# A mixture-of-experts kernel on one core: VectorE's routing written with fewer instructions, and the loops over the experts written out

## The chip, the cores and the metric

The kernel runs on one core of a Trainium2 chip. A core has five engines with instruction streams of their own: TensorE (PE, and PEld for its weight loads), VectorE (DVE), ScalarE (ACT), GpSimd (POOL) and SyncE (SP, which here only starts transfers). They wait for each other through semaphores. The metric is the device time of one execution in microseconds (us); smaller is better.

## The reference, cut to what matters

4096 tokens of 256 numbers come from a small projection chosen by each row's subject. A gate scores 64 experts for each token, the best six are kept, each token goes through its six experts, and a shared branch is added.

```python
y = einsum('bct,bcd->bdt', x, weights[subjects]) + bias[subjects]   # tokens xf (4096, 256)
scores = softmax(xf @ gate_w.T)                  # (4096, 64)
gate_vals, idx = top_k(scores, 6)
pos = running count of tokens in the expert, in the order of the tokens
buf[expert, pos] = token                         # kept where pos < CAPACITY = 128
h = silu(xe @ w1.T) * (xe @ w3.T); ye = h @ w2.T # per expert, 128 rows, 176 inner columns
routed = sum over the six of ye * gate_val
z = (silu(xf @ sw1.T) * (xf @ sw3.T)) @ sw2.T    # shared branch, 352 inner columns
out = x + routed + z
```

## The kernel before, in words

The 4096 tokens are 32 tiles of 128 rows, in 8 groups of 4 tiles (512 tokens). The order of the work is written out by hand: each engine has its own list, and semaphores named `..._done` tie them together.

**Routing.** A `body` treats two groups, `first` and `second`, and there are four bodies (b = 0 to 3), all written out. PE multiplies the token rows with the projection (`rows`), transposes them (`turn_rows`) and makes the gate's `logits` of a group in PSUM. DVE takes the row maximum and subtracts it (`shifted_logits`, L745 to L755), finds the best eight of each row and marks the best six (`choose`, L757 to L769; two columns of a huge number fill two of the eight places). POOL sums the marks of a group (`carry_of`), and PE turns marks into the running position of each token in its expert (`positions`, L1102). DVE makes a slot number from it (`slots_of`, L780), sorts the six slots of each token out and splits them into expert and position (`codes_of`, L790), and writes both as one-hot rows (`one_hot_exp`, `one_hot_pos`, L803 to L821), which PE multiplies into a table of token numbers per expert and position (`table_of`). ACT takes the exponentials of two groups (`exp_of`, L577), DVE sums them (`sums_of`, L771) and POOL divides (`scores_of`). Inside the body these steps run one group or two late, in the order of DVE's list `body` (L873). After the last body a tail finishes groups 5 to 7 (L943 to L954), and `indices` (L930) copies the table out. Only then can POOL gather the first rows of the experts.

ACT needs a table for the exponential and another one for the SiLU of the shared branch, and loads each (`load_table`, L536) before its use in every body.

**Experts.** For each of the 64 experts POOL gathers 128 token rows by index (L500), PE transposes them, multiplies with w1 and w3 (`up`, L1233) and w2 (`down_e`, L1251), and POOL adds the result to an accumulator in memory (L516). ACT rounds weights and rows to a short form, DVE makes the remainders (`left_of_w`, L917). Pieces of the shared branch (L1137, L1153) stand between the experts on PE. Experts 0 to 7 are written out; 8 to 55 are two passes of a loop of 24 on PE (L1274), ACT (L701) and DVE (L1011), with counts held in registers; POOL has a loop of eight experts (L526) and SP one of four (L354). The last eight are written out again.

**End.** The accumulators are read back and added to the shared branch and x, and the output is stored.

Of the kernel before, what the change touches and what calls it, by code (L numbers as in the profile page):

```python
# [4 lines left out]

# [8 lines left out]
E, TOPK, INTER, CAP = 64, 6, 176, 128  # L14
SINTER = 2 * INTER
P = 128
# [4 lines left out]
GT = 4  # L21
# [22 lines left out]
UNCHOSEN = 64 * 128  # L44
# [3 lines left out]
HALF_CAP = CAP / 2 - 0.5  # L48
# [22 lines left out]
def build_adaln_moe(nc, x, subj, table, gate_t, w13_t, w2_t, sw13_t, sw2_t, out):  # L71
# [4 lines left out]
    with ctx:  # L76
# [62 lines left out]
        slot1 = sb("slot1", [P, GT, E], F32)  # L139
        slotv = sb("slotv", [P, GT, E], F32)  # L140
        s8 = sb("s8", [P, GT, 8], F32)
        pos_h = sb("pos_h", [P, GT, 8, 2], F16)
        exp_h = sb("exp_h", [P, GT, 8, 2], F16)
# [44 lines left out]
        iota_p = sb("iota_p", [P, 1], F32)  # L188
        warm = sb("warm", [P, 1], F32)
# [28 lines left out]
        for name in (  # L218
# [4 lines left out]
            "rowmax_done", "shift_done", "key_done", "top8_done", "left_done", "chosen_done", "pair_done", "gsum_done",  # L223
            "carry_done", "exp_done", "esum_done", "warm_done", "recip_done", "score_done", "p_stored",
            "pos_done", "slot1_done", "slotv_done", "s8_done", "exp_code_done", "code_done",
# [69 lines left out]
        def _(sp):  # L295
# [93 lines left out]
        def _(pool):  # L389
# [3 lines left out]
            nc.gpsimd.memset(earlier[:, :], 1.0)  # L393
            nc.gpsimd.memset(mark[:, :], -float(UNCHOSEN))
            nc.gpsimd.memset(ones[:, :], 1.0)
# [26 lines left out]
            nc.gpsimd.iota(slot0[:, :], [[CAP, E]], base=UNCHOSEN + CAP, channel_multiplier=0,  # L422
                           allow_small_or_imprecise_dtypes=True)
            nc.gpsimd.iota(iota_e[:, :], [[CAP, E]], base=CAP, channel_multiplier=0,
                           allow_small_or_imprecise_dtypes=True)
            nc.gpsimd.iota(iota_c[:, :], [[1, P]], base=0, channel_multiplier=0,
# [99 lines left out]
            with pool.Fori(1, E // XS - 1) as it:  # L526
# [8 lines left out]
        def _(act):  # L535
# [6 lines left out]
            load_table(ACT.Exp, 0)  # L542
# [158 lines left out]
            with act.Fori(0, LOOPED // PER_LB) as it:  # L701
# [29 lines left out]
        def _(dve):  # L731
# [5 lines left out]
            nc.vector.tensor_tensor(row_base[:, :], block_row[:, :], iota_p[:, :], ALU.add).then_inc(s["row_base_done"], 1)  # L737
            dve.wait_ge(s["subj_in"], SPT * 16)
# [6 lines left out]
            def shifted_logits(g, par, b):  # L745
# [584 lines left out]
```

## Time and profile before

| | |
|---|---|
| median of 3 runs | 397.25 us (395.94 to 397.41) |
| profiled execution | 398.18 us; its span from first to last instruction 396.4 us |
| busy in the span | PE 324.5, PEld 291.9, DVE 283.5, ACT 201.0, POOL 236.4 us |
| mean granted TensorE clock | 0.944 of full speed |
| memory traffic | 87.86 MB, 222 GB/s mean |

The profile is of one execution. A row of a timeline gives start, duration, engine, line of the kernel, output and input; in brackets stands how long the engine had been idle before, and what ended that. Times in a timeline are us from the first instruction of the span. Rows with x4 are four instructions in succession. The span falls into the routing (0 to about 112 us), the experts (to about 351 us) and the end.

### The profile page before, as it was taken

How to read it: one execution, taken by the hardware profiler on the slowest of the kernel's cores; microseconds unless marked ns; L12 is line 12 of the kernel's file. 1: busy time of each engine (PE TensorE's matmuls, PEld its weight loads, DVE VectorE, ACT ScalarE, POOL GpSimd, SP SyncE). 2: the span in 40 equal slices, each digit the busy share in tenths (PEclk: the TensorE clock that was granted, in tenths of full speed). 3: DMA queues.
4: the chain of work that ended last, by engine and by line, in shares of the span. 5: the costliest groups of instructions: out<-in, count | busy, mean ns of one | idle time of the engine just before them, and what ended most of it. 6: DMA issues, size and time to landing. Idle time of an engine off the chain costs nothing. (4 is left out here: it accounts for less than half of the span.)

```text
span 396.4 us, 8641 instructions
## 1 busy us (share of the span) xinstructions
PE 324.5 (82%) x2259; PEld 291.9 (74%) x2259; DVE 283.5 (72%) x853; ACT 201.0 (51%) x472; POOL 236.4 (60%) x218
## 2 busy tenths in 40 slices
PE   0678888773857999999999996999999997899640
PEld 0567886762756988888889985999889996789540
DVE  0086879999974686777777863677877867844884
ACT  1356477667253655556466652565566645532300
POOL 5786837524145576878877875577887777660000
PEclk9999989698667999999999999999999999999995
DMA  5499847860564789899999987699999989759997
GB/s 192 120 335 314 272 161 235 270 230 10 152 194 123 172 198 266 214 246 236 217 237 249 257 224 162 181 237 245 217 228 250 246 211 276 150 59 297 349 365 266
DMA packets 63780, 87.86 MB, mean 222 GB/s; under 512 B 9632, under 2 KB 47232, under 8 KB 63744
## 3 DMA queue, kind: packets, MB, share of 16 engines
q1 hardware_dynamic: 50432, 66.45, 53.1%
q0 software_dynamic: 13312, 21.00, 27.0%
q8 instruction: 14, 0.23, 0.2%
q14 instruction: 22, 0.18, 0.2%
HBM read 60.95 MB, written 26.48 MB: 221 GB/s over the span
## 5 line engine op out<-in xcount | busy, mean ns | idle before, releaser
L516 POOL DMA_INDIRECT acc_dram<-front,wi x64 | 105.5, 1648 | 44.3 <-ACT front L679 12.5
L500 POOL DMA_INDIRECT back<-rows_dram,ri x56 | 62.3, 1112 | 19.5 <-issue 14.3
L917 DVE TENSOR_TENSOR ylo<-w,yhi 128x352 fp32r<-128x352 f32 x128 | 66.4, 520 | 5.1 <-ACT yhi L651 4.9
L1251 PE MATMUL bank<-w,front 88*128 88x256 f32 x256 | 65.9, 379 | 2.0 <-issue 1.4
L1137 PE MATMUL bank<-yhi,sw13hi 128*128 128x256 f32 (+1 forms) x192 | 57.3, 298 | 5.4 <-DVE hf L829 5.1
L1233 PE MATMUL bank<-yhi 128*128 128x352 f32 x128 | 51.0, 399 | 6.3 <-DVE ylo L917 6.3
L1137 PE MATMUL bank<-yhi,sw13lo 128*128 128x256 f32 (+1 forms) x192 | 56.2, 292 | 0.0
L1137 PE MATMUL bank<-ylo,sw13hi 128*128 128x256 f32 (+1 forms) x192 | 56.0, 291 | 0.0
L651 ACT CAST yhi<-w 128x704 fp32r<-128x704 f32 x64 | 50.6, 792 | 0.0
L1251 PEld LDWEIGHTS bank<-w,front 88*128 88x128 f32 x256 | 45.1, 189 | 5.9 <-issue 2.4
L679 ACT COPY front<-bank 128x256 f32<-128x256 f32 x64 | 23.8, 372 | 47.7 <-PE bank L1251 36.0
L590 ACT ACTIVATE sg<-bank 128x256 f32<-128x256 f32 (+1 forms) x48 | 18.2, 381 | 50.6 <-PE bank L1137 50.6
L829 DVE TENSOR_TENSOR hf<-sg,bank 128x256 f32<-128x256 f32 (+1 forms) x48 | 20.1, 418 | 32.3 <-ACT sg L590 29.2
L1233 PE MATMUL bank<-ylo,yhi 128*128 128x352 f32 x128 | 41.9, 327 | 0.0
L1233 PE MATMUL bank<-yhi,ylo 128*128 128x352 f32 x128 | 41.8, 326 | 0.0
L1137 PEld LDWEIGHTS bank<-yhi,sw13hi 128*128 128x128 f32 (+1 forms) x192 | 36.7, 191 | 6.4 <-issue 5.6
L409 POOL DMA_INDIRECT wblk<-table,sel_row x32 | 34.3, 1071 | 11.5 <-issue 8.2
L983 DVE COPY front<-bank 88x256 f32<-88x256 f32 x64 | 26.6, 415 | 18.0 <-PE bank L1242 14.2
L1137 PEld LDWEIGHTS bank<-ylo,sw13hi 128*128 128x128 f32 (+1 forms) x192 | 36.8, 192 | 0.0
L1137 PEld LDWEIGHTS bank<-yhi,sw13lo 128*128 128x128 f32 (+1 forms) x192 | 36.8, 192 | 0.0
L1233 PEld LDWEIGHTS bank<-yhi 128*128 128x128 f32 x128 | 24.4, 191 | 13.3 <-DVE ylo L917 11.2
L674 ACT ACTIVATE front<-bank 128x176 f32<-128x176 f32 x64 | 20.3, 317 | 24.2 <-PE bank L1233 23.3
(116 smaller groups left out, 738.3 us busy)
## 6 DMA issues: line engine op xcount, KB each, us to landing
w<-w_t SPq DMA_DIRECT2D x64, 352.0 KB
w<-w_t SPq DMA_DIRECT2D x64, 176.0 KB
acc_dram<-zeros SPq DMA_DIRECT2D x15, 512.0 KB, 6.6
x_all<-x SPq DMA_DIRECT2D x8, 512.0 KB, 6.0
rows_dram<-front SPq DMA_DIRECT2D x8, 512.0 KB, 3.3
out<-x_all SPq DMA_DIRECT2D x8, 512.0 KB, 6.2
back<-acc_dram SPq DMA_DIRECT2D x6, 512.0 KB, 7.3
y_all<-acc_dram SPq DMA_DIRECT2D x6, 512.0 KB, 7.8
```

Source lines behind the costliest of these rows:

```text
L409: pool.indirect_dma_start(wblk[:, g % WRING, q, :], None, table, bass.IndirectOffsetOnAxis(sel_row[:, g * GT + q:g * GT + q + 1], 0), boun ...
L500: pool.indirect_dma_start(xe[:, slot, :], None, rows_dram, bass.IndirectOffsetOnAxis(index, 0), bounds_check=N - 1, oob_is_err=False).then ...
L516: pool.indirect_dma_start(acc_dram[a], bass.IndirectOffsetOnAxis(wi[:, slot, 0:1], 0), ey[:, slot, :], None, bounds_check=N + CAP - 1, oob ...
L651: nc.scalar.copy(w13hi[slot % 2], w13[:, slot, :, :]).then_inc(s["whi_done"], 1)
L674: nc.scalar.activation(eg[:, slot % 2, :], h_ps[:, 0:INTER], ACT.Silu).then_inc(s["eg_done"], 1)
L679: nc.scalar.copy(ey[:, slot, :], ey_ps).then_inc(s["eyrow_done"], 1)
L829: nc.vector.tensor_tensor(hf[0:m, u % 2, :], sg[0:m, u % 2, :], unit_ps[u % 2][0:m, 1, :], ALU.mult).then_inc(s["hf_done"], 1)
L917: nc.vector.tensor_tensor(w13lo[slot % 2][:, k, :], w13[:, slot, k, :], w13hi[slot % 2].bitcast(F32)[:, k, :], ALU.subtract).then_inc(s["w ...
L983: nc.vector.tensor_copy(ehT[0:IH, slot % 2, :, :], ehT_ps).then_inc(s["ehT_done"], 1)
L1137: last = mm(unit_ps[u % 2][0:m, w, :], wt[:, k, cols], y[:, k, bass.ds(slot * GTOK + (u % 2) * HTOK, HTOK)], start=(n == 0), stop=(n == 3 ...
L1233: last = mm(h_ps, xt[i][:, k, :], wt[i][:, k, :], start=(n == 0), stop=(n == 3 * KD - 1))
L1251: last = mm(ey_ps, ehT[0:IH, slot % 2, k, :], w2[:, slot, k, :], start=(k == 0), stop=(k == 1))
```

## The change

1. `shifted_logits`: one subtraction over four tiles and one floor over them become four instructions, each of which subtracts the tile's own maximum and applies the floor.
2. `choose`: the mark is a comparison with a constant instead of one between two tiles.
3. `slots_of`: the test against the capacity is gone. Positions now count in steps of 1/32, so that a token beyond the 128 places still has a number of its own in the expert's range and matches no column of the one-hot rows. The constants follow (`earlier`, `ones`, `mark`, `slot0`, `iota_e`, `iota_c`, and `step_p` for the count of empty places).
4. `sums_of`: the sums come from ACT, whose exponentials are now eight instructions with an accumulator output.
5. `codes_of` works on six columns instead of eight, and the second of its two steps loses an addition.
6. One-hots: in the bodies one instruction for the four tiles of a group; in the tail one for each tile, as before.
7. ACT loads a table only where the kind of function really changes.
8. PE's `logits` and `positions` wait for `key_done` where they waited for `shift_done`.
9. The loops over the experts on all five engines are written out (`Fori` becomes `for`), with constants for registers.

```diff
-HALF_CAP = CAP / 2 - 0.5
+STEP = 1 / 32
+HALF_CAP = CAP / 2 - STEP
...
-            with sp.Fori(1, E // SLOTS - 1) as it:
+            for it in range(1, E // SLOTS - 1):
...
-            with pool.Fori(1, E // XS - 1) as it:
+            for it in range(1, E // XS - 1):
...
-                load_table(ACT.Exp, b * 2 + 1)
-                act.wait_ge(s["key_done"], b * 2 + 2)
+                if 0 < b <= EARLY:
+                    load_table(ACT.Exp, next(tables))
                 wait(act, s["score_done"], b)
-                nc.scalar.activation(exps[:, :, :, :], key[:, :, :, 0:E], ACT.Exp).then_inc(s["exp_done"], 1)
-                load_table(ACT.Silu, b * 2 + 2)
+                for par in range(2):
+                    act.wait_ge(s["key_done"], b * 2 + par + 1)
+                    for q in range(GT):
+                        last = nc.scalar.activation(exps[:, par, q, :], key[:, par, q, 0:E], ACT.Exp,
+                                                    accum_out=esum[:, par, q:q + 1])
+                last.then_inc(s["exp_done"], 1)
+                if b < EARLY or b == NB - 1:
+                    load_table(ACT.Silu, next(tables))
...
-            with act.Fori(0, LOOPED // PER_LB) as it:
+            for it in range(LOOPED // PER_LB):
...
-                nc.vector.tensor_tensor(k64, lg_ps, rowmax[:, :].unsqueeze(2).to_broadcast([P, GT, E]),
-                                        ALU.subtract).then_inc(s["shift_done"], 1)
-                dve.wait_ge(s["shift_done"], g + 1)
-                nc.vector.tensor_scalar(k64, k64, FLOOR, None, ALU.max).then_inc(s["key_done"], 1)
+                for q in range(GT):
+                    last = nc.vector.tensor_scalar(k64[:, q, :], lg_ps[:, q, :], rowmax[:, q:q + 1], FLOOR, ALU.subtract, ALU.max)
+                last.then_inc(s["key_done"], 1)
...
-                nc.vector.tensor_tensor(mine, left[:, :, 0:E], key[:, par, :, 0:E], ALU.is_lt).then_inc(s["chosen_done"], 1)
+                nc.vector.tensor_scalar(mine, left[:, :, 0:E], GONE / 2, None, ALU.is_lt).then_inc(s["chosen_done"], 1)
...
-                nc.vector.tensor_reduce(esum[:, :, :], exps[:, :, :, :], AX.X, ALU.add).then_inc(s["esum_done"], 1)
-                dve.wait_ge(s["esum_done"], b + 1)
...
-                nc.vector.tensor_tensor(slot1[:, :, :], pos_ps, slot0[:, :].unsqueeze(1).to_broadcast([P, GT, E]),
-                                        ALU.add).then_inc(s["slot1_done"], 1)
-                dve.wait_ge(s["slot1_done"], r + 1)
-
-                nc.vector.scalar_tensor_tensor(slotv[:, :, :], pos_ps, float(CAP - UNCHOSEN), slot1[:, :, :],
-                                               ALU.is_lt, ALU.mult).then_inc(s["slotv_done"], 1)
+                nc.vector.tensor_tensor(slotv[:, :, :], pos_ps, slot0[:, :].unsqueeze(1).to_broadcast([P, GT, E]),
+                                        ALU.add).then_inc(s["slotv_done"], 1)
...
-                for q in range(GT):
-                    one_hot(onepos[:, par, q, :, :], iota_c[:, :], pos_h[:, q, :, :], P).then_inc(s["onepos_done"], 1)
+                for q in range(0, GT, tiles):
+                    one_hot(onepos[:, par, q:q + tiles, :, :], iota_c[:, :], pos_h[:, q:q + tiles, :, :], P,
+                            tiles).then_inc(s["onepos_done"], tiles)
...
-            with dve.Fori(0, LOOPED // PER_LB) as it:
+            for it in range(LOOPED // PER_LB):
...
-                wait(pe, s["shift_done"], g)
+                wait(pe, s["key_done"], g)
...
-            with pe.Fori(0, LOOPED // PER_LB) as it:
+            for it in range(LOOPED // PER_LB):
```

The order of the work stays; instructions go or change their form. On DVE, the first half of body 2 reads before (`slot` is `slot1` or `slot0`, `s` the eight best of `slotv`, `back` the one-hot rows, `bank` PSUM):

```order
L806 TENSOR_TENSOR back<-iota_c,pos_h 128x768 x4
L783 TENSOR_TENSOR slot<-bank,slot 128x256
L787 SCALAR_TENSOR_TENSOR slotv<-bank,slot 128x256
L806 TENSOR_TENSOR back<-iota_e,exp_h 128x384 x4
L774 TENSOR_REDUCE esum<-exps 128x8
L777 RECIPROCAL rsum<-esum 128x8
L794 MAX s<-slotv 128x8 x4
L798 TENSOR_SCALAR exp_h<-s 128x64
L800 SCALAR_TENSOR_TENSOR pos_h<-s,exp_h 128x64
L748 TENSOR_REDUCE rowmax<-bank 128x4
L752 TENSOR_TENSOR key<-bank,rowmax 128x4x64
L755 TENSOR_SCALAR key<-key 128x4x64
```

and now:

```order
L808 TENSOR_TENSOR back<-iota_c,pos_h 128x3072
L790 TENSOR_TENSOR slotv<-bank,slot 128x256
L808 TENSOR_TENSOR back<-iota_e,exp_h 128x1536
L784 RECIPROCAL rsum<-esum 128x8
L797 MAX s<-slotv 128x8 x4
L801 TENSOR_SCALAR exp_h<-s 128x48
L803 TENSOR_TENSOR pos_h<-s,exp_h 128x48
L758 TENSOR_REDUCE rowmax<-bank 128x4
L763 TENSOR_SCALAR key<-bank,rowmax 128x64 x4
```

The capacity test and the sum have gone, eight one-hot instructions are two, and the shift is four instructions that read PSUM.

On ACT, from the payload of body 2's second half to the rows of body 3 (`warm` is the small activation that calls a table in, `front` the rows), before:

```order
L606 ACTIVATE back<-back,ids 128x384 x4
L539 ACT_TABLE_LOAD
L539 ACTIVATE warm<-zeros 128x1
L582 ACTIVATE exps<-key 128x512
L539 ACT_TABLE_LOAD
L539 ACTIVATE warm<-zeros 128x1
L556 ACTIVATE front<-bank,wblk 128x256 x4
```

and now:

```order
L615 ACTIVATE back<-back,ids 128x384 x4
L588 ACTIVATE exps,esum<-key 128x64 x8
L559 ACTIVATE front<-bank,wblk 128x256 x4
```

Both table loads have gone there, and the one exponential is eight.

On DVE, where the first pass of 24 experts ends and the second begins (`wi` and `ri` are indices, `ylo<-w,yhi` the remainder of weights), before, with the branch back to the loop's first row at its end:

```order
L917 TENSOR_TENSOR ylo<-w,yhi 128x352
L923 ISA
L923 COPY ri<-idx_read 128x1
L1011 REGISTER_ALU
L1011 COMPARE_AND_BRANCH
```

and now, straight into expert 32:

```order
L923 TENSOR_TENSOR ylo<-w,yhi 128x352
L929 COPY ri<-idx_read 128x1
L989 COPY front<-bank 88x256
L976 TENSOR_TENSOR ylo<-bank,yhi 128x2x128
L923 TENSOR_TENSOR ylo<-w,yhi 128x352
L934 COPY wi<-idx_write 128x1
```

The register work and the branch have gone, and nothing stands in another place. PE and ACT have the same edge at the same expert.

## Rows read from the trace of the kernel before

**Rows 1.** Busy time by stage: window, us, PE, PEld, DVE, ACT, POOL, clock, DMA.
```profile
31.10:58.20 27.10, 22.52 (x191) 21.38 (x190) 19.60 (x67) 17.57 (x38) 16.53 (x24) 0.94 0.79 254
58.20:112.30 54.10, 37.50 (x360) 32.62 (x358) 51.01 (x190) 33.98 (x65) 20.69 (x28) 0.84 0.58 179
149.60:236.20 86.60, 84.36 (x555) 75.61 (x552) 64.26 (x200) 49.66 (x125) 66.82 (x50) 1.00 0.93 238
236.20:250.60 14.40, 9.95 (x54) 8.74 (x54) 6.25 (x19) 4.45 (x12) 7.09 (x6) 0.88 0.68 169
```

**Rows 2.** Timeline of DVE in body 3: start, us, engine, line, operation.
```profile
81.01 0.41 DVE L783 TENSOR_TENSOR slot<-bank,slot 128x256 f32<-128x256 f32 x1
81.46 0.42 DVE L787 SCALAR_TENSOR_TENSOR slotv<-bank,slot 128x256 f32<-128x256 f32 x1
81.80 1.15 DVE L806 TENSOR_TENSOR back<-iota_e,exp_h 128x384 f16<-128x384 f16 x4
82.87 0.68 DVE L774 TENSOR_REDUCE esum<-exps 128x8 f32<-128x512 f32 x1
...
85.59 0.42 DVE L752 TENSOR_TENSOR key<-bank,rowmax 128x256 f32<-128x256 f32 x1
86.05 0.29 DVE L755 TENSOR_SCALAR key<-key 128x256 f32<-128x256 f32 x1
86.25 1.96 DVE L806 TENSOR_TENSOR back<-iota_c,pos_h 128x768 f16<-128x768 f16 x4
88.13 0.41 DVE L783 TENSOR_TENSOR slot<-bank,slot 128x256 f32<-128x256 f32 x1
```

**Rows 3.** Timeline of DVE: the nearest rows to a short instruction on 64 columns.
```profile
94.35 0.61 DVE L761 MAX8 top<-key 128x8 f32<-128x66 f32 x4
...
112.38 0.33 DVE L936 TENSOR_SCALAR empty<-bank,iota_p,dump_p 128x64 f32<-128x64 f32 x1
```

**Rows 4.** Timeline of DVE and POOL: long floors, and what POOL did meanwhile.
```profile
21.47 3.32 DVE L755 TENSOR_SCALAR key<-key 128x256 f32<-128x256 f32 x1
...
67.18 1.45 DVE L755 TENSOR_SCALAR key<-key 128x256 f32<-128x256 f32 x1
...
22.13 2.49 POOL L462 TENSOR_TENSOR ylo<-y_all,yhi 128x512 fp32r<-128x512 f32 x2
```

**Rows 5.** Timeline of ACT at the end of body 2.
```profile
76.54 0.63 ACT L582 ACTIVATE exps<-key 128x512 f32<-128x512 f32 x1 [1.23 <-DVE key L755]
77.18 1.28 ACT L539 ACT_TABLE_LOAD   x1
```

**Rows 6.** Timeline of PE: two of the logits in bodies 2 and 3.
```profile
71.40 3.17 PE L1099 MATMUL bank<-gate_sb,y_all 128*128 128x64 f32 x16 [2.58 <-DVE slotv L787]
...
82.41 1.90 PE L1099 MATMUL bank<-gate_sb,y_all 128*128 128x64 f32 x16
```

**Rows 7.** Timeline of ACT: results of experts 6, 8, 30, 32 and 54.
```profile
149.64 0.37 ACT L679 COPY front<-bank 128x256 f32<-128x256 f32 x1 [0.55 <-PE bank L1251]
...
158.11 0.37 ACT L679 COPY front<-bank 128x256 f32<-128x256 f32 x1 [0.27 <-PE bank L1251]
...
236.19 0.37 ACT L679 COPY front<-bank 128x256 f32<-128x256 f32 x1 [0.62 <-DMA acc_dram<-front,wi]
...
250.58 0.37 ACT L679 COPY front<-bank 128x256 f32<-128x256 f32 x1 [0.27 <-PE bank L1251]
...
326.65 0.37 ACT L679 COPY front<-bank 128x256 f32<-128x256 f32 x1 [0.63 <-PE bank L1251]
```

**Rows 8.** Waits of DVE without a releaser, 236.2 to 250.6 us, then 149.6 to 236.2.
```profile
DVE front L983 <- issue: 3.0, 1, 3.0
DVE hf L829 <- issue: 2.5, 1, 2.5
...
DVE hf L829 <- issue: 0.3, 1, 0.3
```

**Rows 9.** The page's DMA queues: packets and MB of one instruction queue.
```profile
q8 instruction: 14, 0.23, 0.2%
```

More of the change, by code:

```diff
@@ L222, in build_adaln_moe @@
             "yhi_done", "ylo_done", "hf_done", "hThi_done", "sum_done", "y_done", "yrow_done", "yT_done", "ytr_done", "lg_done",
[L223 to L225 removed]
+            "rowmax_done", "key_done", "top8_done", "left_done", "chosen_done", "pair_done", "gsum_done",
+            "carry_done", "exp_done", "warm_done", "recip_done", "score_done", "p_stored",
+            "pos_done", "step_done", "iota_c_done", "slotv_done", "s8_done", "exp_code_done", "code_done",
             "onepos_done", "oneexp_done", "payload_done", "tab_done", "tab_final", "idxf_done", "empty_done", "idx_read_done", "idx_done",
@@ L392, in _ @@
             nc.gpsimd.memset(ident[:, :], 1.0)
-            nc.gpsimd.memset(earlier[:, :], 1.0)
-            nc.gpsimd.memset(mark[:, :], -float(UNCHOSEN))
-            nc.gpsimd.memset(ones[:, :], 1.0)
+            nc.gpsimd.memset(earlier[:, :], STEP)
+            nc.gpsimd.memset(mark[:, :], float(CHOSEN))
+            nc.gpsimd.memset(ones[:, :], STEP)
             nc.gpsimd.memset(zeros[:, :], 0.0)
@@ L541, in _ @@
             act.wait_ge(s["pool_const"], 1)
-            load_table(ACT.Exp, 0)
+            tables = itertools.count()
+            load_table(ACT.Exp, next(tables))
             def round_shared_weights():
@@ L577, in exp_of @@
             def exp_of(b):
-                load_table(ACT.Exp, b * 2 + 1)
-                act.wait_ge(s["key_done"], b * 2 + 2)
+                if 0 < b <= EARLY:
+                    load_table(ACT.Exp, next(tables))
                 wait(act, s["score_done"], b)
-                nc.scalar.activation(exps[:, :, :, :], key[:, :, :, 0:E], ACT.Exp).then_inc(s["exp_done"], 1)
-                load_table(ACT.Silu, b * 2 + 2)
+                for par in range(2):
[6 more added lines that the diff above has]
+                    load_table(ACT.Silu, next(tables))
             def silu(g, u):
@@ L796, in codes_of @@
                 dve.wait_ge(s["s8_done"], r + 1)
-                twice = s8[:, :, :].unsqueeze(3).to_broadcast([P, GT, 8, 2])
+                twice = s8[:, :, 0:TOPK].unsqueeze(3).to_broadcast([P, GT, TOPK, 2])
                 nc.vector.tensor_scalar(exp_h[:, :, :, :], twice, TO_CAP, -TO_CAP, ALU.add, ALU.add).then_inc(s["exp_code_done"], 1)
                 dve.wait_ge(s["exp_code_done"], r + 1)
-                nc.vector.scalar_tensor_tensor(pos_h[:, :, :, :], twice, HALF_CAP, exp_h[:, :, :, :],
-                                               ALU.add, ALU.subtract).then_inc(s["code_done"], 1)
@@ L803, in one_hot @@
-            def one_hot(out, columns, code, width):
-                shape = [P, TOPK, width // 2, 2]
-                return nc.vector.tensor_tensor(out.rearrange("p k (c w) -> p k c w", w=2),
+                nc.vector.tensor_tensor(pos_h[:, :, :, :], twice, exp_h[:, :, :, :], ALU.subtract).then_inc(s["code_done"], 1)
+            def one_hot(out, columns, code, width, tiles):
+                shape = [P, tiles * TOPK, width // 2, 2]
+                return nc.vector.tensor_tensor(out.rearrange("p q k (c w) -> p (q k) c w", w=2),
@@ L807, in one_hot, with one_hot_pos @@
                                                columns.rearrange("p (c w) -> p c w", w=2).unsqueeze(1).to_broadcast(shape),
-                                               code[:, 0:TOPK, :].unsqueeze(2).to_broadcast(shape), ALU.is_equal)
-            def one_hot_pos(r, par, tables=None):
+                                               code.rearrange("p q k w -> p (q k) w").unsqueeze(2).to_broadcast(shape), ALU.is_equal)
+            def one_hot_pos(r, par, tables=None, tiles=GT):
                 dve.wait_ge(s["code_done"], r + 1)
@@ L818, in one_hot_exp @@
+            def one_hot_exp(r, par, payloads=None, tiles=GT):
                 dve.wait_ge(s["code_done"], r + 1)
                 wait(dve, s["payload_done"], (r - 1 if payloads is None else payloads) * GT)
-                for q in range(GT):
-                    one_hot(oneexp[:, par, q, :, :], iota_e[:, :], exp_h[:, q, :, :], E).then_inc(s["oneexp_done"], 1)
+                for q in range(0, GT, tiles):
+                    one_hot(oneexp[:, par, q:q + tiles, :, :], iota_e[:, :], exp_h[:, q:q + tiles, :, :], E,
+                            tiles).then_inc(s["oneexp_done"], tiles)
@@ L943, in _ @@
             choose(NG - 1, 1)
-            one_hot_exp(NG - 3, 1)
-            one_hot_pos(NG - 3, 1)
+            one_hot_exp(NG - 3, 1, tiles=1)
+            one_hot_pos(NG - 3, 1, tiles=1)
             sums_of(NB - 1)
@@ L948, in _ @@
             codes_of(NG - 2)
-            one_hot_exp(NG - 2, 0)
-            one_hot_pos(NG - 2, 0)
+            one_hot_exp(NG - 2, 0, tiles=1)
+            one_hot_pos(NG - 2, 0, tiles=1)
             slots_of(NG - 1)
             codes_of(NG - 1)
-            one_hot_exp(NG - 1, 1)
-            one_hot_pos(NG - 1, 1)
+            one_hot_exp(NG - 1, 1, tiles=1)
+            one_hot_pos(NG - 1, 1, tiles=1)
             indices()
@@ L1108, in positions @@
                 else:
-                    wait(pe, s["shift_done"], r + 2)
+                    wait(pe, s["key_done"], r + 2)
                 grp = chosen[:, bass.ds(r * GT, GT), :]
```

21 lines of the change are left out of this document (12 added, 9 removed).

## The prediction

> **What bounds the kernel now.** I read the busy times by stage first, because the shares of the whole span mix three stages with different limits. In the routing from 58.2 to 112.3 us DVE is busy 51.0 of 54.1 us and PE only 37.5 [rows 1]; the rest of DVE's time is hardly more than hand-over between its instructions. DVE sets the pace there, so an instruction taken out of its list is worth its whole step, as long as PE can follow. In body 1, 31.1 to 58.2 us, DVE has 19.6 of 27.1 us [rows 1]: there PE, ACT and POOL pass work round, and less DVE work counts only in part. Among the experts PE has 84.4 of 86.6 us in the first pass of 24, at full clock [rows 1]. PE sets the pace, and nothing that DVE or ACT saves counts, with one exception: 236.2 to 250.6 us, where the loop goes back. PE has 9.95 of 14.4 us there, and the granted clock is 0.88 in the mean [rows 1], so for a part of it PE ran at the lower of its two levels, 1.2 GHz instead of 2.4.
>
> **The routing, 58.2 to 112.3 us.** The steps are read from one start to the next, in body 3.
>
> *Capacity test.* L783 to L787 takes 0.45 us (81.01 to 81.46), L787 to the next 0.34 [rows 2]. One instruction with the 0.34 step stays, so 0.45 us goes; six groups have it in this stage, two of them with a wait behind it (0.40 there): 2.6 us.
>
> *Sums.* L774 takes 0.68 us [rows 2], three times here: 2.0 us. The reciprocal stays.
>
> *One-hots.* Four of 384 columns take 1.07 us (81.80 to 82.87), four of 768 take 1.88 (86.25 to 88.13) [rows 2]. That is 0.81 us for 1536 more columns, 0.53 ns each, and leaves 0.26 us for four beginnings, 0.065 each. Eight groups of four become eight single ones: 24 beginnings, 1.6 us. Whoever waits for the first quarter now waits for the whole: ACT's payload starts some 0.8 us later and PE's table with it. ACT is busy 34.0 of 54.1 us, and PE reads the table a step of logits later, which covers it; without that cover it would cost 0.8 us in each of four groups.
>
> *Shift and floor.* Before: 0.46 us to the floor (85.59 to 86.05) and 0.20 to the next [rows 2], 0.66 together. Now four instructions on 64 columns, which the trace doesn't have. Nearest from below are four MAX8 of 66 columns in 0.61 us, from above four times the 0.33 us of L936, the only one here that reads 64 columns of PSUM with per-partition operands: 1.32 [rows 3]. I take 0.70, by MAX8, since those too stand in succession without a wait. So the ordinary group gives nothing back. But the floor is sometimes long: 1.45 us at 67.18 and 3.32 at 21.47, which ends right behind POOL's L462 (22.13 to 24.62) [rows 4]. The new form doesn't read its tile from SBUF. I take this wait as gone: 1.16 us in this stage, less four times 0.04: 1.0 us, between -1.5 (at 1.32) and 1.4.
>
> The Trainium skill (VectorE: DVE Perf Modes, the section on the TRN2 errata) speaks against this edit: each instruction has a fixed cost, 120 cycles from PSUM and 58 from SBUF, beside its columns. By its figures four times (120 + 64) cycles at 0.96 GHz are 0.77 us, an estimate, against 0.59 for the old pair, so each group would lose 0.18 us, and the four of this stage 0.7. It has 0.39 for L752, where the row has 0.42.
>
> *Mark.* One tile is read instead of two; I price it like the floor, 0.29 instead of 0.42 us: five times 0.13, 0.6 us. It can be held as the floor was; two such holds of 1.2 us would turn it to -1.8.
>
> *Codes* lose 16 of 64 columns twice: 0.1 us.
>
> Together 7.9 us of DVE time. PE must follow: its logits wait for the slots and DVE's next shift for the logits; this step takes 1.90 us at full clock, but 3.17 where PE had just been idle for 2.58 [rows 6]. Between slots and shift DVE had one-hots, sum and codes of some 3 us to do in the meantime; now it has 2, so it will wait a little in the first half of bodies 2 and 3. The two waits moved to `key_done` come some 0.25 us later too. I take 1.5 us back, between 0 and 4.
>
> **Bodies 0 and 1.** The 3.32 us floor shrinks by 3.0, but the mark behind it now asks for what POOL holds until 24.62, so the list comes out some 1.8 us earlier and not 3.0. I carry 1.8 through body 1, because the SiLU, the hand-over to POOL and PE's shared units all start from it; bounds 0 and 3.0. The new constants cost one small DVE instruction, under 0.2 us, inside this.
>
> **ACT.** Of its eight table loads of 1.28 us four go, among them both at the end of body 2 [rows 5]. The eight exponentials replace one of 0.63 us; four of them run before the second key. I price all this at nothing, since ACT isn't the pace-setter. If the accumulator made each cost 0.6, the four behind the key would take 2.4 us, hardly more than the 0.63 and 1.28 that they replace.
>
> The routing gives 7.9 - 1.5 + 1.8 = 8.2 us.
>
> **The edge of the loop.** From expert 30's result to expert 32's it takes 14.4 us (236.19 to 250.58); the same two places of the first pass took 8.5 (149.64 to 158.11) [rows 7]. That is 5.9 us. DVE stands 3.0 and 2.5 us there with no releaser, and 0.3 in the whole first pass [rows 8]: instructions were missing. The 24 experts took 86.55 us in the first pass and 90.46 in the second (236.19 to 326.65) [rows 7], 3.9 us more; that is the low bound, if the second pass without its edge ran like the first. But away from the edge the second is faster, 22 experts in 76.07 us against 78.08, so I stay near 5.9: 5.5 us. The first pass runs straight through its code, so it shows what written-out code does. Registers on PE cost nothing at 97% busy. SP's and POOL's loops show no such gap; I give them nothing. The end stage starts with the last expert and moves along whole.
>
> **Sum.** 8.2 + 5.5 = 13.7 us. The profiled execution took 398.18 us, so 384.5; the median of the runs lies 0.9 lower, which gives 383.5 us.
>
> **Rivals.**
> *PE becomes the bound of the routing.* Its clock is 0.84 there [rows 1]; with every logits at 3.17 us DVE waits 1.3 us more in each of some three places, and body 1 gives nothing: the routing gives about 4, the time is 388. For it: the 2.58 us wait in front of the slow logits [rows 6]. Against: with less DVE work PE has shorter pauses. Chance 0.17.
> *Short instructions from PSUM are dear.* At 0.33 us each the four of a group cost 0.62 more than I took, 2.5 us in the DVE-bound stage: 386. The row of L936 speaks for it, MAX8 against it [rows 3]. The rule of the skill cited above points this way. Chance 0.12.
> *The stall at 236 to 250 us has another cause* (expert 30's result waited for a scatter to land [rows 7]) and stays: 389. Against it stand DVE's waits without releaser [rows 8]. Chance 0.09.
> *Slower: written-out code is not there in time.* It has to be brought in while the DMA engines are 0.93 busy [rows 1]; one instruction queue alone moved 14 packets [rows 9]. Where a block comes late, the price is that of the edge, 5.5 us. From the third late block on the 13.7 us are lost; with four it is 383.5 + 22 = 405. Against it: the first pass is such code, and lost 0.3 us on DVE [rows 8]. Chance 0.03.
> *No change:* two or more of these fall together and eat nearly all: 396. Chance 0.04.
>
> **How the numbers follow.** The forecast keeps 0.55. Its own bounds: all good ends (no wait for PE, 1.4 for the shift, 3.0 for body 1, 5.9 at the edge) give 17, so 380; I go to 378 for what POOL's holds on one-hots may add. Above, the rivals at 386, 388 and 389 are inside, and the bad ends of shift, mark and PE together with the low edge come to 391. Outside stay "slower", "no change" and some tails. A measurement of this kernel tells about 0.5%, 2 us, from no change: faster 0.93, same 0.04, slower 0.03.
>
> **What would show it.** In the changed profile: the index copy behind `indices` at about 104 us instead of 112.3; DVE's stage still over 90% busy; four shift instructions in 0.6 to 0.8 us and none over 1; no exponential table load in bodies 2 and 3; results of experts 30 to 32 within 8 to 9 us, with the clock at full there and no DVE wait without releaser over 1 us. The prediction is wrong if DVE in bodies 2 and 3 waits over 4 us for logits, if marks stand behind POOL, or if waits without releaser are strewn over experts 32 to 55.

## The result, and the profile after

The changed kernel takes 393.6 us in the median of 20 executions (391.28 to 397.84), the kernel before 397.33 us in 20 (393.8 to 398.54). The ratio is 0.9923, 95% interval 0.9898 to 0.9948: faster by 3.1 us, between 2.1 and 4.1. The ratios in this document compare the faster executions of both kernels, those within 1.5% of each kernel's fastest, and so differ somewhat from ratios of the medians. The forecast was 383.5 us, and its range ended at 391.

| | before | after |
|---|---|---|
| profiled execution, span | 398.18, 396.4 us | 392.55, 390.7 us |
| busy: PE, DVE, ACT, POOL | 324.5, 283.5, 201.0, 236.4 us | 322.7, 268.5, 200.2, 240.6 us |
| copy of the index table starts | 112.27 us | 111.61 us |
| expert 30 to expert 32 | 14.39 us | 8.48 us |
| last expert's result to the end of the span | 45.3 us | 45.2 us |

DVE has 15 us less to do, and POOL, whose program hardly changed, is busy for 4.2 us more. The index copy, which was to come 8.2 us earlier, comes 0.7 us earlier. The two profiles differ by 5.6 us, more than the 3.1 of the ratio, and the edge of the loop alone makes 5.9.

Busy time by stage after, the same stages and columns as in [rows 1] (body 1, the rest of the routing, the first 24 looped experts, the edge):

```profile
29.23:59.29 30.06, 24.71 (x202) 23.44 (x201) 16.06 (x61) 17.96 (x58) 19.43 (x25) 0.89 0.76 249
59.29:111.61 52.32, 37.69 (x361) 32.29 (x358) 43.99 (x165) 32.03 (x88) 24.06 (x28) 0.87 0.59 181
148.70:235.50 86.80, 83.22 (x554) 75.87 (x552) 63.18 (x199) 49.57 (x125) 67.50 (x50) 1.00 0.93 235
235.50:243.98 8.48, 7.75 (x54) 7.07 (x53) 6.22 (x20) 4.35 (x11) 6.84 (x6) 1.00 0.98 254
```

In the second row DVE is busy for 43.99 us where it had 51.01, but the stage is only 1.8 us shorter: DVE's share fell from 94% to 84%. Body 1 starts 1.85 us earlier than before and ends 1.1 us later; it is 3.0 us longer. The time that DVE saved became time in which DVE waits. Its waits from the start of body 1 to the index copy, after (for whom: total, times, longest):

```profile
DVE rowmax L758 <- PE bank L1105: 6.5, 3, 2.8
DVE hf L833 <- POOL hTlo L436: 4.4, 1, 4.4
DVE hf L833 <- ACT sg L599: 3.2, 3, 2.2
DVE x_all L856 <- PE bank L1159: 3.2, 2, 1.7
DVE slotv L790 <- PE bank L1122: 1.7, 1, 1.7
```

and before:

```profile
DVE x_all L852 <- PE bank L1153: 2.5, 2, 1.4
DVE hf L829 <- ACT sg L590: 2.4, 2, 2.2
DVE rowmax L748 <- PE bank L1099: 1.8, 1, 1.8
```

Waiting for POOL is new, and so is waiting for the positions (`slotv`), which PE makes when it has POOL's sums. The timelines of POOL and DVE, after, put side by side show why POOL was late. POOL:

```profile
42.43 2.25 POOL L436 TENSOR_TENSOR hTlo<-hf,hThi 128x256 fp32r<-128x256 f32 x1
44.84 1.70 POOL L411 DMA_INDIRECT wblk<-table,sel_row  x1 [0.16 <-issue]
...
50.48 1.41 POOL L436 TENSOR_TENSOR hTlo<-hf,hThi 128x256 fp32r<-128x256 f32 x2
...
61.33 1.88 POOL L443 TENSOR_TENSOR pair<-chosen 128x128 f32<-128x128 bf16 x1 [6.45 <-DVE chosen L778]
...
67.72 2.39 POOL L411 DMA_INDIRECT wblk<-table,sel_row  x1 [0.30 <-ACT front L559]
...
77.62 0.43 POOL L443 TENSOR_TENSOR pair<-chosen 128x128 f32<-128x128 bf16 x1
78.14 1.92 POOL L446 TENSOR_TENSOR gsum<-pair 128x64 f32<-128x64 f32 x1
```

DVE at the same times:

```profile
41.20 2.91 DVE L808 TENSOR_TENSOR back<-iota_c,pos_h 128x3072 f16<-128x3072 f16 x1
...
44.70 0.94 DVE L808 TENSOR_TENSOR back<-iota_e,exp_h 128x1536 f16<-128x1536 f16 x1
...
51.30 0.42 DVE L833 TENSOR_TENSOR hf<-sg,bank 96x256 f32<-96x256 f32 x1 [4.36 <-POOL hTlo L436]
...
61.16 1.75 DVE L808 TENSOR_TENSOR back<-iota_c,pos_h 128x3072 f16<-128x3072 f16 x1
...
67.50 1.75 DVE L808 TENSOR_TENSOR back<-iota_c,pos_h 128x3072 f16<-128x3072 f16 x1
...
78.14 1.74 DVE L808 TENSOR_TENSOR back<-iota_c,pos_h 128x3072 f16<-128x3072 f16 x1
```

(`hTlo` are the remainders of the shared branch, `left_of_h`; `pair` and `gsum` are steps of POOL's sums of marks; L411 issues the gathers of weights.) Each slow remainder, pair or sum shown here lies under a one-hot of 3072 columns and ends a little behind it: the pair of 61.33 us ends at 63.21, the one-hot at 62.91. A pair with only short instructions beside it takes 0.43 us (77.62). Even issuing an indirect DMA is held: 2.39 and 1.70 us, where most take 1.00. The first of the two lies beside a one-hot of 3072 columns, the second beside one of 1536 (44.70), and each ends 0.9 us behind it. It works the other way too: the one-hot of 41.20 takes 2.91 us and not 1.75, with POOL's `scores` (41.43, 1.05 us) beside it. In the kernel before, with four one-hots of 768 columns, POOL's same pairs read:

```profile
60.35 0.68 POOL L441 TENSOR_TENSOR pair<-chosen 128x128 f32<-128x128 bf16 x1 [5.78 <-DVE chosen L769]
...
78.82 0.68 POOL L441 TENSOR_TENSOR pair<-chosen 128x128 f32<-128x128 bf16 x1 [2.16 <-DVE chosen L769]
```

The trace before had an issue of POOL held in the same way, which I had not read: it lies beside a long instruction of DVE with two inputs, and ends 0.9 us behind it too (DVE's row first, then POOL's):

```profile
26.94 1.62 DVE L864 TENSOR_TENSOR sw13lo<-back,sw13hi 128x1408 fp32r<-128x1408 f32 x1
...
27.41 2.01 POOL L409 DMA_INDIRECT wblk<-table,sel_row  x1 [0.30 <-issue]
```

The Trainium skill (Advanced Engine Details and Errata, Miscellaneous Facts) says that the Pool engine shares a read and a write interface with VectorE and conflicts with VectorE instructions that run in a 2-port mode or have two SBUF inputs. The rows agree: the one-hot has two inputs, and POOL got in only at the end of DVE's instruction, so what was one instruction of 1.75 us cost POOL up to that much.

PE then waits in turn. Its timeline, after:

```profile
52.03 0.55 PE L1159 MATMUL bank<-sw2hi,hThi 128*128 128x256 f32 x1 [4.08 <-POOL hTlo L436]
52.38 0.41 PE L1159 MATMUL bank<-sw2lo,hThi 128*128 128x256 f32 x1
...
57.77 0.28 PE L1159 MATMUL bank<-sw2hi,hThi 128*128 128x256 f32 x1
...
80.50 0.31 PE L1117 MATMUL bank<-chosen,earlier 128*128 128x256 bf16 x1 [2.94 <-POOL carry L448]
```

Behind the 4.08 us the matmuls take 0.41 us each until 56.65 and 0.28 later: PE came out of the wait at its lower clock, 1.2 GHz, and ran 4.6 us of body 1 there (granted clock 0.50 from 52.03 to 56.65 us; from 51 to 59 us it is 0.64, where it was 0.79 before).

### The profile page after: what moved, and what is told of

Its sections match the earlier page's. It is cut to its first block and busy times, and to the rows that moved or that the text cites. A ratio compares the mean times of both kernels' runs of the same rounds, so it can differ in the third digit from the quotient of the medians.

```text
span 390.7 us, 7712 instructions
## 1 busy us (share of the span) xinstructions
PE 322.7 (83%) x2259; PEld 292.8 (75%) x2259; DVE 268.5 (69%) x829; ACT 200.2 (51%) x523; POOL 240.6 (62%) x218
## 5 line engine op out<-in xcount | busy, mean ns | idle before, releaser
L502 POOL DMA_INDIRECT back<-rows_dram,ri x56 | 61.2, 1092 | 18.7 <-issue 12.2
L1143 PE MATMUL bank<-yhi,sw13hi 128*128 128x256 f32 (+1 forms) x192 | 56.5, 294 | 4.0 <-DVE hf L833 4.0
L1143 PE MATMUL bank<-yhi,sw13lo 128*128 128x256 f32 (+1 forms) x192 | 55.2, 288 | 0.0
L1143 PE MATMUL bank<-ylo,sw13hi 128*128 128x256 f32 (+1 forms) x192 | 55.0, 286 | 0.0
L1239 PE MATMUL bank<-yhi 128*128 128x352 f32 x128 | 50.2, 392 | 3.7 <-DVE ylo L923 3.7
L411 POOL DMA_INDIRECT wblk<-table,sel_row x32 | 34.7, 1086 | 11.7 <-issue 8.4
L1143 PEld LDWEIGHTS bank<-yhi,sw13hi 128*128 128x128 f32 (+1 forms) x192 | 35.9, 187 | 4.6 <-issue 4.5
L1143 PEld LDWEIGHTS bank<-ylo,sw13hi 128*128 128x128 f32 (+1 forms) x192 | 35.9, 187 | 0.1
L1143 PEld LDWEIGHTS bank<-yhi,sw13lo 128*128 128x128 f32 (+1 forms) x192 | 35.8, 186 | 0.0
L1159 PE MATMUL bank<-sw2hi,hThi 128*128 128x256 f32 (+1 forms) x96 | 29.1, 303 | 6.7 <-POOL hTlo L436 4.1
```

Of the source, the lines that this page charges most:

```text
L411: pool.indirect_dma_start(wblk[:, g % WRING, q, :], None, table, bass.IndirectOffsetOnAxis(sel_row[:, g * GT + q:g * GT + q + 1], 0), boun ...
L502: pool.indirect_dma_start(xe[:, slot, :], None, rows_dram, bass.IndirectOffsetOnAxis(index, 0), bounds_check=N - 1, oob_is_err=False).then ...
L1143: last = mm(unit_ps[u % 2][0:m, w, :], wt[:, k, cols], y[:, k, bass.ds(slot * GTOK + (u % 2) * HTOK, HTOK)], start=(n == 0), stop=(n == 3 ...
L1159: last = mm(z_ps[h][:, q, :], ht[0:m, c, tok:tok + P], wt[0:m, c, :], start=(n == 0), stop=(n == 3 * len(SCH) - 1))
L1239: last = mm(h_ps, xt[i][:, k, :], wt[i][:, k, :], start=(n == 0), stop=(n == 3 * KD - 1))
```

## The experiments

Ratios are to the kernel before, run on the same chip in the same series, with 95% intervals, from 6 to 12 executions each. e1 to e4, e5 to e8, e9 to e12 and e13 to e16 are four series. Runs of different series are compared by their ratios. "Index copy" is the start of the copy of the index table in the profile, so it is read from one execution. Each expectation gives its theories in its own words; theory P is the one just told, that POOL is held out by the long one-hots and what waits for POOL loses.

| run | ratio | median | index copy | expert 30 to 32 |
|---|---|---|---|---|
| e1 loops alone | 0.9961 [0.9922, 1.0001] | 392.93 | 112.33 | 8.46 |
| e2 routing alone | 1.0003 [0.9965, 1.0040] | 396.47 | 111.98 | 10.82 |
| e3 one-hots by tile | 0.9796 [0.9739, 0.9852] | 387.56 | 106.28 | 8.45 |
| e4 remainders first | 0.9725 [0.9672, 0.9778] | 385.37 | 103.29 | 8.45 |
| e5 both | 0.9739 [0.9683, 0.9795] | 385.80 | 104.99 | 8.44 |
| e6 before, remainders first | 0.9970 [0.9925, 1.0014] | 396.00 | 108.74 | 11.62 |
| e7 two tiles | 0.9818 [0.9758, 0.9878] | 389.74 | 107.36 | 8.48 |
| e8 wide one-hots by tile | 0.9822 [0.9759, 0.9886] | 388.93 | 105.57 | 8.45 |
| e9 by tile, one signal | 0.9798 [0.9734, 0.9861] | 388.93 | 106.44 | 8.49 |
| e10 three loops out | 0.9874 [0.9840, 0.9907] | 391.69 | 111.00 | 8.45 |
| e11 other two loops out | 1.0009 [0.9969, 1.0050] | 397.57 | 112.36 | 13.26 |
| e12 wide by tile, remainders first | 0.9743 [0.9688, 0.9797] | 385.33 | 103.96 | 8.45 |

**The two halves of the change.** e1 writes the five loops out in the kernel before; e2 is the changed kernel with its loops back.

```diff
-            with pe.Fori(0, LOOPED // PER_LB) as it:
+            for it in range(LOOPED // PER_LB):
```

> The kernel before with nothing but the five loops written out. Theory A (the edge of the loop cost 5.9 us, and the routing part of the change costs some 2 us of it again): 5 to 6.5 us faster than before, about 391.5 us, ratio 0.984 to 0.988; experts 30 to 32 within 8 to 9 us. Rival B (part of the edge is given back later, because POOL's scatters or the transfers were ahead at the edge): no more than 3.5 us faster, ratio 0.991 or above, and the later experts fall back.

> The changed kernel with the five loops back. Theory A: the shorter routing by itself brings nothing or is a loss, because POOL now sets the pace in it: 0 to 3 us slower than before, 397 to 400 us. Rival B: the routing gives some 1 to 3 us and the loops the rest: 394 to 396 us.

The routing by itself moved nothing, within 0.4%; e2 lies between the ranges of its two theories. The index copies say the same: 111.6 to 112.6 us in the three profiles with the changed routing (the change, e2, e15), 110.9 to 112.4 in the six with the routing of before (the kernel before, e1, e10, e11, e13, e14). The edge was there, but smaller than the 5.5 us taken: 1.5 us by the ratio, 2.9 by the medians, which is what rival B had. So the routing's 8.2 us are missing, all of them.

**Which part of the routing gives it back.** e3 writes the one-hots of the bodies tile by tile again, with all else as changed; e4 leaves them long and lets POOL make its remainders (`left_of_h`, L436) before it issues the gathers of weights that stood ahead of them in its list.

```diff
-            def one_hot_pos(r, par, tables=None, tiles=GT):
+            def one_hot_pos(r, par, tables=None, tiles=1):
...
-            def one_hot_exp(r, par, payloads=None, tiles=GT):
+            def one_hot_exp(r, par, payloads=None, tiles=1):
```

```diff
-                if ahead < NG:
-                    gather_weights(ahead)
...
+                if ahead < NG:
+                    gather_weights(ahead)
```

> The changed kernel with its one-hots in the bodies again one instruction for each tile (24 more instructions, 1.6 us more of DVE time). Theory P (one merged one-hot of 3072 columns keeps POOL out of SBUF for its whole length, so POOL's sums of marks, remainders and gathers come late and the routing waits for POOL): faster than the changed kernel by 2 to 5 us, 388.5 to 391.5 us; POOL's pair of L443 back to 0.4 to 0.7 us from 1.9, and PE's wait for the carry before the positions of body 3 (2.9 us) gone or under 1.5. Rival Q (the routing is bound by PE and the hand-overs, merged or not): within 1 us of the changed kernel or slower by up to 1.6.

> The changed kernel with POOL's remainders of units 3 to 5 in body 1 put ahead of the gather of the weights of group 5 (before they stand behind its four issues, 5.5 us). Theory P: POOL's list is what DVE (4.4 us) and PE (4.1 us) wait for in body 1, so both waits go to under 1.5 us, PE keeps the full clock there, and 3 to 5 us are gained: 388.5 to 390.5 us. Rival Q: the wait only moves to the next hand-over (the gather is then late for its rows, or PE's logits are): within 1 us of the changed kernel, with a wait of PE for the gathered weights of group 5 of some 3 us.

Both gave more than expected. To take the merging back, which costs DVE 24 beginnings, makes the changed kernel faster by 1.3% (0.9796 against 0.9923). Moving POOL's remainders, with no instruction taken out anywhere, gives 2.0%; e16 against e15, further down and in one series, differ by that edit alone and give 2.0% again. In e4 DVE's waits no longer have POOL among them, though POOL is still held (DVE's waits, then POOL's timeline):

```profile
DVE rowmax L758 <- PE bank L1105: 4.5, 2, 2.7
DVE hf L833 <- ACT sg L599: 3.2, 3, 2.2
DVE slotv L790 <- PE bank L1122: 0.9, 1, 0.9
DVE x_all L856 <- PE bank L1159: 0.8, 1, 0.8
```

```profile
42.31 2.26 POOL L436 TENSOR_TENSOR hTlo<-hf,hThi 128x256 fp32r<-128x256 f32 x1
...
55.04 1.70 POOL L448 TENSOR_TENSOR carry<-carry,gsum 128x64 bf16<-128x64 bf16 x1
```

What counted in body 1 was not the hold alone but what stood behind it: four gathers of weights, 1.3 us each, between a held instruction and the remainders that DVE and PE wait for.

**Is it the hold, or the later signal?** With one long instruction ACT's payload also starts a quarter later. e9 writes four instructions but gives one signal, behind the fourth.

```diff
-                for q in range(0, GT, tiles):
-                    one_hot(onepos[:, par, q:q + tiles, :, :], iota_c[:, :], pos_h[:, q:q + tiles, :, :], P,
-                            tiles).then_inc(s["onepos_done"], tiles)
+                for q in range(GT):
+                    last = one_hot(onepos[:, par, q:q + 1, :, :], iota_c[:, :], pos_h[:, q:q + 1, :, :], P, 1)
+                last.then_inc(s["onepos_done"], GT)
```

(`one_hot_exp` likewise.)

> The changed kernel with the one-hots of the bodies written tile by tile again, but with one signal behind the fourth tile, so that ACT and PE start as late as with the one long instruction. Theory P (a long one-hot keeps POOL out of the memory for its whole length, and what waits for POOL loses): the breaks between the tiles come back, so the time is that of the form by tiles, 386 to 389.5 us, ratio to the kernel before 0.974 to 0.984; POOL's pair L443 takes 0.4 to 0.9 us and no longer 1.88. Theory S (what counts is that ACT's payload and PE's table start a quarter earlier): the time stays at that of the change, 392 to 395 us, ratio 0.990 to 0.997, whatever POOL's rows show.

The hold: e9 stands where e3 stands, and its index copy comes within 0.2 us of e3's. POOL's timeline in e9 has the short pairs again, and a short remainder in body 1:

```profile
42.42 1.08 POOL L436 TENSOR_TENSOR hTlo<-hf,hThi 128x256 fp32r<-128x256 f32 x1
...
59.08 0.67 POOL L443 TENSOR_TENSOR pair<-chosen 128x128 f32<-128x128 bf16 x1 [5.88 <-DVE chosen L778]
...
76.51 0.67 POOL L443 TENSOR_TENSOR pair<-chosen 128x128 f32<-128x128 bf16 x1 [2.14 <-DVE chosen L778]
```

and by stage (columns as in [rows 1]) DVE is back at 94%, 46.59 of 49.40 us:

```profile
29.00:57.04 28.04, 24.26 (x203) 22.97 (x202) 17.15 (x68) 18.17 (x58) 18.00 (x25) 0.94 0.82 271
57.04:106.44 49.40, 37.79 (x361) 31.26 (x358) 46.59 (x189) 32.14 (x88) 20.47 (x28) 0.86 0.62 192
```

**Length of the piece.** e7 merges two tiles instead of four, e8 merges the narrow one-hots alone.

```diff
e7
-            def one_hot_pos(r, par, tables=None, tiles=GT):
+            def one_hot_pos(r, par, tables=None, tiles=GT // 2):
...
-            def one_hot_exp(r, par, payloads=None, tiles=GT):
+            def one_hot_exp(r, par, payloads=None, tiles=GT // 2):
e8
-            def one_hot_pos(r, par, tables=None, tiles=GT):
+            def one_hot_pos(r, par, tables=None, tiles=1):
```

> The changed kernel with one-hots of two tiles each in the bodies (twice as many as the changed kernel has, half as long). Theory P (what counts is how long one instruction holds POOL out): between the changed kernel and the one by tile, 389 to 392 us, with holds of POOL of 0.9 to 1.1 us. Rival R (two kinds of wait only happen to meet in the merged form, and any other cut would do): as fast as by tile, 387 to 388.5 us.

> The changed kernel with only the wide one-hots (positions, 768 columns a tile) by tile; those of the experts (384 a tile) stay merged, 0.95 us each. Theory P: the long holds of 1.75 us are gone, so most of the gain of the version by tile comes: 387.5 to 390 us. Rival: the experts' one-hots matter as much: 391 us or more.

Both stand near e3 and cannot be told from it, though e7's median lies in theory P's range and not in R's. The instruction of 1.75 us does the harm; those of 0.95 us (four narrow tiles) and 0.9 (two wide ones) cost less than the 0.6% that this comparison can tell. They hold POOL too: its pairs under the wide ones of e7 take 1.08 us.

**Do the two remedies add up, and was POOL's place a loss already before?** e5 has the diffs of e3 and e4, e6 that of e4 in the kernel before, e12 those of e4 and e8.

> The changed kernel with both edits: one-hots one instruction for each tile, and POOL's remainders ahead of the gather. Theory P (POOL held out of SBUF, and its order in body 1, are two costs that add in part): faster than either alone, 382 to 385 us, ratio to before 0.963 to 0.970. Rival Q (either edit alone already moves the bound to PE, whose work of body 1 and the logits' hand-overs remain): no faster than the better of the two, 385 to 388 us.

> The kernel before, with loops and long routing, with POOL's remainders of units 3 to 5 ahead of the gather. Theory P (DVE was the bound there, and POOL's place in the list only became one when DVE's list was shortened): PE waits 1.3 us less for the remainder in body 1, DVE's list stays full; 0 to 2.5 us faster, 393.5 to 396 us. Rival Q (POOL's order was already the bound before, whatever the routing): 4 us or more faster, below 392 us.

> The changed kernel with POOL's remainders ahead of the gather of weights, and the wide one-hots alone by tiles. The two edits were worth 8 and 5 us apart and no more than the larger one together when all one-hots went by tiles. Theory P with PE's logits as the next limit: 384 to 387 us, ratio 0.968 to 0.980, not to be told from the remainders alone. If the hold of POOL still cost anything behind the new order: 380 to 383.5 us, ratio below 0.966.

They don't add up: e5 and e12 end where e4 does. In e5, up to the index copy, DVE waits 4.3 us for logits in two places, and PE 5.3 for one-hot rows (in the tail) and 4.0 for POOL's sums. Which of these is the next limit was not tested. In the kernel before, the same move of POOL's remainders brings the index copy 3.5 us forward in the profile but only 0.3% in the ratio, with an interval that holds 1; its profiled execution was the fastest of its 12 (390.76 us), so it says little of the others. How much one profile says, e16 shows as well: it has e4's routing, and its index copy came at 106.39 us where e4's came at 103.29 (profiled executions 389.70 and 387.32 us).

**The edge.** e10 writes out only PE's, ACT's and DVE's loops in the kernel before, e11 only POOL's and SP's.

```diff
e10, likewise on ACT and DVE
-            with pe.Fori(0, LOOPED // PER_LB) as it:
+            for it in range(LOOPED // PER_LB):
e11, likewise on SP
-            with pool.Fori(1, E // XS - 1) as it:
+            for it in range(1, E // XS - 1):
```

> The kernel before with only the loops on PE, ACT and DVE written out; POOL's and SP's stay loops. Theory A (the gap behind expert 30 is the going back of these three loops): expert 30 to 32 takes 8.4 to 9 us in the profile, ratio to the kernel before 0.986 to 0.998 (the gap was 2.4 to 5.9 us in three profiles). Theory B (the gap comes from POOL's or SP's loop, which goes back at the same expert): expert 30 to 32 stays at 10.5 to 14.5 us, ratio 0.996 to 1.004.

> The kernel before with only the loops on POOL and SP written out. Theory A: nothing, ratio 0.996 to 1.004, expert 30 to 32 still takes 10.5 to 14.5 us. Theory B: the gap goes, 8.4 to 9 us, ratio 0.986 to 0.998.

The gap belongs to the three loops. The same rows of ACT as in [rows 7], experts 30, 31 and 32, in e11:

```profile
236.53 0.37 ACT L679 COPY front<-bank 128x256 f32<-128x256 f32 x1 [0.63 <-PE bank L1251]
242.31 0.37 ACT L679 COPY front<-bank 128x256 f32<-128x256 f32 x1 [1.41 <-PE bank L1251]
249.79 0.37 ACT L679 COPY front<-bank 128x256 f32<-128x256 f32 x1 [1.06 <-PE bank L1251]
```

and in e10:

```profile
234.70 0.37 ACT L679 COPY front<-bank 128x256 f32<-128x256 f32 x1 [0.55 <-PE bank L1251]
239.46 0.37 ACT L679 COPY front<-bank 128x256 f32<-128x256 f32 x1 [0.48 <-PE bank L1251]
243.15 0.37 ACT L679 COPY front<-bank 128x256 f32<-128x256 f32 x1 [0.19 <-PE bank L1251]
```

But e10's ratio was better than that of e1, which writes out all five. Four more runs on one chip asked whether POOL's and SP's written-out loops cost something: e13 is e1 and e14 is e10 once more, e15 and e16 are the change and e4 with these two loops back.

> The kernel before with all five loops written out, once more, now beside the form with three on one chip. Theory C (writing out POOL's and SP's loops costs some 3 us of what the other three gain): ratio 0.992 to 1.000, above that of the three loops by 0.005 or more. Theory D (both forms gain the same, and the two earlier comparisons, 0.9961 and 0.9874, differ by chip and draw): 0.987 to 0.994, within 0.003 of the three loops.

> The kernel before with only PE's, ACT's and DVE's loops written out, once more. Theory C: 0.984 to 0.991 as the first time. Theory D: 0.987 to 0.994, within 0.003 of the form with five.

> The changed kernel with the loops of POOL and SP back, the other three written out. Theory C: 3 us faster than the change, ratio to the kernel before 0.981 to 0.988. Theory D: like the change, 0.989 to 0.995.

> The fastest form so far (the change with POOL's remainders ahead of the gather of weights, 0.9725) with the loops of POOL and SP back. Theory C: ratio 0.962 to 0.969, some 382 us. Theory D: 0.969 to 0.977, some 385 us.

| run | ratio | median |
|---|---|---|
| e13 five loops | 0.9926 [0.9861, 0.9991] | 392.74 |
| e14 three loops | 0.9976 [0.9916, 1.0035] | 392.02 |
| e15 the change, POOL and SP looped | 0.9964 [0.9908, 1.0019] | 392.45 |
| e16 e4, POOL and SP looped | 0.9762 [0.9675, 0.9849] | 384.62 |

They cost nothing that can be told: by the ratios the order of the two is now the other way round, and e15 and e16 are no better than the change and e4. e14 and e15 came out above the ranges of both theories. What this comparison can tell is 0.6%, so a cost of 2 us stays possible. Over e1, e10, e13 and e14 the medians lie 2.9, 4.3, 3.9 and 4.6 us below the kernel before, 3.9 in the mean; by the ratios it is 1.5, 5.0, 2.9 and 1.0, 2.6 in the mean.

Part of the edge is given back later, as e1's rival B has it. From the result of expert 54 to the last it takes 24.4 to 25.7 us in the four profiles with the three loops (25.1 in the mean), and 25.4 to 28.0 in the fourteen without (26.2): 1.1 us more. Why was not looked into.

## Why the prediction was wrong, point by point

*The routing, step by step.* The sizes of DVE's instructions were nearly right. Its stage has 7.0 us less DVE work (51.01 to 43.99), against 7.9 forecast. The four shift instructions take 0.86 us, and 0.78 to the next start, where I took 0.70. The estimate by the Trainium skill's rule on fixed costs (VectorE: DVE Perf Modes, the TRN2 errata) was 0.77, and the trace is on its side. None was held, and the rival of dear short instructions falls: they cost 0.08 us a group more than I took, not 0.62. The mark takes 0.29 to 0.38 us, near the forecast, and once 0.83 (97.29 us, beside POOL's L464). The long one-hot takes 1.67 us to the next start against 1.88 for four: 0.21 saved, 0.195 forecast.

```profile
61.16 1.75 DVE L808 TENSOR_TENSOR back<-iota_c,pos_h 128x3072 f16<-128x3072 f16 x1
62.83 0.42 DVE L790 TENSOR_TENSOR slotv<-bank,slot 128x256 f32<-128x256 f32 x1
...
66.72 0.86 DVE L763 TENSOR_SCALAR key<-bank,rowmax 128x64 f32<-128x64 f32 x4
67.50 1.75 DVE L808 TENSOR_TENSOR back<-iota_c,pos_h 128x3072 f16<-128x3072 f16 x1
```

*The step that failed* is "an instruction taken out of its list is worth its whole step, as long as PE can follow". The condition named PE and left out POOL. POOL stands in the chain twice, with the remainders in body 1 and with the sums ahead of the positions, and I priced the merged one-hots only by DVE's beginnings and by who waits for their first quarter. Their price to POOL stood in the sum at nothing, or even as a gain (the range's 378 "for what POOL's holds on one-hots may add"). I had read the hold, in [rows 4], as something POOL does to DVE; it holds as well the other way, and the merging made DVE's share of it four times as long. e9 shows that it is this, and by e3 and e9 the merging, 1.6 us of my sum on the gain side, costs 1.3% or 5 us. The other edits of the routing did nearly what I had said: in e3 and e9 the index copy comes at 106.3 and 106.4 us, 5.5 us earlier than the mean of the six profiles with the routing of before, where my sum without the merging has 6.6.

*Bodies 0 and 1.* Body 1 did start 1.85 us earlier, as forecast (1.8). It was not carried through: POOL's remainder took 2.25 us instead of 0.80, the first of the four gathers behind it 1.70 instead of 1.17, and DVE stood for 4.36 us. The two holds are 2.0 us of that; in e9, where these two take 1.08 and 1.17, DVE still waits 1.7 for POOL. e4 takes the gathers out of that place, and then the index copy comes at 103.29 us, where I had said about 104. That is not the forecast come true after all: by e6's one profile 3.5 us of it belong to the move itself, and 5.5 to the routing.

*DVE waits for PE.* I took 1.5 us back, between 0 and 4. It waits 6.5 us for logits against 1.8 before, 2.6 of it in body 1; of the rest, 2.8 us follow the 2.94 us that PE had waited for POOL's sums. In e9, without the long holds, it is 2.8 in all, 2.6 of it in body 1. So the rival "PE becomes the bound" saw a wait that came, but POOL was behind most of it.

*ACT at nothing* held. Four exponentials with accumulator start to end in 0.96 us, and four table loads are left of eight.

*The edge* has the cause that I gave (e10, e11), and the rival with another cause falls. Its size was read from one execution. In four profiles with these loops, expert 30 to 32 takes 14.39 (before), 13.26 (e11), 11.62 (e6) and 10.82 us (e2); without them it is 8.4 to 8.5 in every one. The excess over 8.45 is 4.1 us in the mean, between 2.4 and 5.9: the profile that I had was the worst of the four. Less the 1.1 us given back behind expert 54 it is 3.0; by medians it is 3.9 and by ratios 2.6, not 5.5.

*Late code*, the slower rival, did not show: the written-out edges all run at 8.4 to 8.5 us, and in the changed kernel PE, ACT and DVE have no wait without a releaser from 150 to 345 us. The instruction queue moved 19 packets instead of 14.

*The signs that I named.* The index copy (111.6 us, not 104) and DVE's share (84%, not over 90) failed. DVE's wait for logits in bodies 2 and 3 is 3.9 us, just under the 4 that were to show the prediction wrong, and one mark stood behind POOL (97.29 us).

*The sum* then reads: routing 0 instead of 8.2, edge 2.6 to 3.9 instead of 5.5, together 2.6 to 3.9; measured 3.1 [2.1, 4.1]. The upper end of my range was also added up wrongly: 2.5 us for the shift, 2.4 for the mark, 2.5 for PE and 1.6 for the edge on top of 383.5 give 392.5 and not 391. The measured 393.6 lies outside either.

The best version found is the change with POOL's remainders first (e4), 385.37 us, 0.9725 [0.9672, 0.9778]; e5, e12 and e16 can't be told from it. What would shorten the routing further was not tried.

## What to carry to other kernels

Before short VectorE instructions over SBUF are merged into a long one, look at what GpSimd does beside them: the beginnings saved here were 0.2 us a group, and the hold cost 5 us in all. An engine counts as covered only when everything behind its late instruction in its own list is covered too: here four issues of 1.3 us stood between a held instruction and the ones waited for, and moving them gave at least as much as shortening the hold (2.0% and 1.3%). A stall that is read from one execution, such as a loop's edge, is one draw, and should be carried with the spread of its like.

## What the runs showed of the hardware that was not expected

In these rows GpSimd and VectorE hold each other out to the end of an instruction, in both directions. On POOL, under a one-hot of 1.75 us, a pair of 0.43 us took 1.88 and a sum of 0.32 took 1.92, and an issue of an indirect DMA took 2.39 instead of 1.00. DVE's L801 on 48 columns took 1.54 us instead of 0.19, and ended at 72.53, just behind POOL's `scores`, which followed an issue of POOL without a pause:

```profile
70.99 1.54 DVE L801 TENSOR_SCALAR exp_h<-s 128x48 f16<-128x48 f32 x1
...
71.42 1.06 POOL L455 TENSOR_TENSOR scores<-exps,rsum 128x512 f32<-128x512 f32 x1
```

An ACT instruction with an accumulator output is two in the trace, 0.24 us for 64 columns and 0.19 for the read, but they overlap, so that the pair costs 0.24 us from start to start:

```profile
72.57 0.24 ACT L588 ACTIVATE exps<-key 128x64 f32<-128x64 f32 x1
72.72 0.19 ACT L588 ACTIVATION_READ_ACCUMULATOR exps<-key 128x1 f32 x1
72.81 0.24 ACT L588 ACTIVATE exps<-key 128x64 f32<-128x64 f32 x1
```

The same branch back of the same three loops cost 2.4 to 5.9 us in four executions, each of another kernel (the kernel before, e2, e6, e11).
